# The second addition of the closing sum moved from VectorE to GpSimd for groups 3 to 7

## The diff under test

VectorE keeps the multiply-adds of all groups and the second addition of groups 0 to 2. For groups 3 to 7 it signals `gated` behind the multiply-adds of a half and goes on to the next half without a wait; GpSimd, behind its last store, waits for `gated` and for ScalarE's `scaled` and does the addition of that half, 128 partitions x 512 float32, both inputs and the output in SBUF. It raises `summed`, for which SyncE waits before each output DMA, as VectorE did.

```diff
+OWN_SUMS = 3
+        gated = sem("gated")
         @block.gpsimd
             for lag in (3, 2, 1):
                 store(REST, lag, at_end)
+
+            for g in range(OWN_SUMS, NS):
+                for h in range(2):
+                    po.wait_ge(gated, 2 * (g - OWN_SUMS) + h + 1)
+                    po.wait_ge(scaled, 2 * g + h + 1)
+                    to = res[:, g, h * B // 2:(h + 1) * B // 2, :]
+                    po.tensor_tensor(to, to, yb[g][:, h * B // 2:(h + 1) * B // 2, D:2 * D], ALU.add).then_inc(summed, 1)
         @block.vector
                         ins = ve.scalar_tensor_tensor(res[:, g, b, :], yb[g][:, b, 0:D],
                                                       gate[:, 0, n:n + 1], res[:, g, b, :], ALU.mult, ALU.add)
+                    if g >= OWN_SUMS:
+                        ins.then_inc(gated, 1)
+                        continue
                     after(ins)
                     ve.wait_ge(scaled, 2 * g + h + 1)
                     to = res[:, g, h * B // 2:(h + 1) * B // 2, :]
                     ve.tensor_tensor(to, to, yb[g][:, h * B // 2:(h + 1) * B // 2, D:2 * D], ALU.add).then_inc(summed, 1)
```

## The computation

```python
x = x + gnn(layernorm(x), adj, ...)                 # (8, 1024, 128), float32
xt = layernorm(x).reshape(N, D)
probs = softmax(xt @ Wr + br)
top_p, top_idx = top_k(probs, 2)
weights = top_p / top_p.sum(-1, keepdims=True)
y = gelu((layernorm(xt) * ln_g + ln_b) @ W1[e] + b1[e]) @ W2[e] + b2[e]     # for every expert e
x = x + (weights[:, :, None] * y[top_idx]).sum(axis=1)
```

## Where the time went without the edit

| what | value |
|---|---|
| runs before | 434.65, 429.82, 435.21 us; median 434.65 us |
| profiled execution | 432.6 us, span 430.7 us |
| VectorE busy | 334.1 us (78% of the span), 901 instructions |
| ScalarE busy | 291.4 us (68%) |
| GpSimd busy | 284.2 us (66%), 302 instructions |
| TensorE busy | 296.7 us (69%) |
| closing sum on VectorE | 397.6 to 426.1 us of the span |

### Its profile

How to read it: one execution, slowest core, us unless ns; L and a number is a source line. 1 busy time by engine, 2 the same in 40 slices (tenths; PEclk the granted TensorE clock), 3 DMA queues, 4 the chain that set the end, 5 groups by cost and what they waited for, 6 DMA issues and landing times.

```text
span 430.7 us, 9772 instructions
## 1 busy us (share of the span) xinstructions
PE 296.7 (69%) x2442; PEld 250.5 (58%) x2443; DVE 334.1 (78%) x901; ACT 291.4 (68%) x607; POOL 284.2 (66%) x302
## 2 busy tenths in 40 slices
PE   0564264999497506138779899999999999996000
PEld 0452253898295304027668788888988988985000
DVE  6666947806049759729688889999999999998995
ACT  2574394536930078039588989989999989989660
POOL 2015677777777778776777667777777777786600
PEclk9999999955757555559899999999999999999555
DMA  6899111111111111164554344444444444459989
GB/s 181 217 299 310 40 51 50 54 46 49 55 51 49 58 51 44 49 147 106 125 112 100 82 92 103 98 92 98 92 98 98 98 98 98 92 80 321 337 238 292
DMA packets 101953, 51.16 MB, mean 119 GB/s; under 512 B 64332, under 2 KB 96538, under 8 KB 101926
## 3 DMA queue, kind: packets, MB, share of 16 engines
q1 hardware_dynamic: 93286, 33.99, 33.2%
q0 software_dynamic: 8640, 16.87, 13.2%
HBM read 19.18 MB, written 23.14 MB: 98 GB/s over the span
## 4 chain that ended last, share of the span: by engine, by line
SPq 44%; DVE 19%; PE 17%; issue 9%; DMA 6%; ACT 3%; POOL 0%; POOLq 0%; ACTq 0%; DVEq 0%
SPq L451 21%; SPq L437 10%; SPq L462 8%; PE bank L1239 4%; PE hidden L1248 3%; DVE stats L877 3%; PE hidden L1267 3%; PE hidden L1217 2%; DMA kept<-pool 2%; PE hidden L1206 2%; PE hidden L1226 2%; PE hidden L1225 1%; SPq L472 1%; DMA picked<-shared,kept 1%; DMA rows<-picked 1%
## 5 line engine op out<-in xcount | busy, mean ns | idle before, releaser
L583 POOL DMA_INDIRECT picked<-shared,kept x142 | 148.2, 1044 | 52.3 <-issue 45.9
L533 POOL DMA_INDIRECT pool<-rows,pos x128 | 131.8, 1029 | 64.3 <-issue 36.6
L1333 PE MATMUL hidden<-shared,w1p 128*128 128x256 f16 x852 | 109.2, 276 | 15.9 <-DMA shared<-pool 14.5
L1351 PE MATMUL bank<-w2p,shared 128*128 x568 | 106.6, 274 | 2.0 <-DVE shared L1114 2.0
L1333 PEld LDWEIGHTS hidden<-shared,w1p 128*128 x852 | 80.7, 99 | 33.6 <-issue 23.0
L1356 PE MATMUL bank<-w2p,shared 128*128 x568 | 90.8, 220 | 0.0
L699 ACT ACTIVATE hidden<-hidden,b1T,scl 128x256 f32<-128x256 f32 x142 | 70.5, 533 | 18.4 <-PE hidden L1333 17.4
L699 ACT ACTIVATE shared<-hidden,b1T,scl 128x256 f32<-128x256 f32 x142 | 72.4, 567 | 0.0
L1239 PE MATMUL bank<-ident,xt 128*128 128x128 f32 x64 | 22.8, 460 | 58.1 <-ACT xt L625 58.1
L1351 PEld LDWEIGHTS bank<-w2p,shared 128*128 128x128 f16 x568 | 55.9, 98 | 8.4 <-issue 2.7
L1356 PEld LDWEIGHTS bank<-w2p,shared 128*128 128x128 f16 x568 | 55.7, 98 | 2.5 <-issue 0.4
(11 more groups left out here) (212 smaller groups left out, 375.4 us busy)
## 6 DMA issues: line engine op xcount, KB each, us to landing
res<-in_x_dram SPq DMA_DIRECT2D x8, 512.0 KB, 6.1
rows<-picked SPq DMA_DIRECT2D x8, 512.0 KB, 7.9
out_dram<-res SPq DMA_DIRECT2D x16, 256.0 KB, 4.3
picked<-shared,kept POOLq DMA_INDIRECT x142
w1f<-in_L_ffn_W_dram SPq DMA_DIRECT2D x1, 2048.0 KB, 12.2
w2f<-in_L_ffn_W_dram SPq DMA_DIRECT2D x4, 512.0 KB, 10.6
pool<-rows,pos POOLq DMA_INDIRECT x128, 2.4
w1f<-picked SPq DMA_DIRECT2D x4, 512.0 KB, 6.0
```

Of the source, the lines that this page charges most:

```text
L533: po.indirect_dma_start(pool, bass.IndirectOffsetOnAxis(ap=pos[:, g, b, which:which + 1], axis=0), rows[:, g, b, :], None).then_inc(landed ...
L583: po.indirect_dma_start(picked, bass.IndirectOffsetOnAxis(ap=kept[:, n, a:a + 1], axis=0), ob[:, n, a, :], None, bounds_check=2 * N - 1, o ...
L1333: mm = pe.matmul(o, w1p[:, bass.ds(w + (2 * c + wa) * P, P)], bT[:, k, xa, :], start=(m == 0), stop=(m == 2))
L1351: return pe.matmul(o[:, a * UNIT:(a + 1) * UNIT], hp[:, n % 3, 0, s], w2p[:, bass.ds(w + 2 * c * P, 2 * P)], start=(c == 0 and a == 0), st ...
```

## Timing with the edit

Slower: a run takes 1.2% more time than it did.

The kernel with the change takes 436.87 us (median of 4 runs, 433.83 to 437.13), the kernel before 432.24 us with the run taken beside it (4 runs, 427.41 to 435.21): ratio 1.0123, 95% interval 1.008 to 1.0166. In a second comparison, on the chip of the first four experiments, it was 435.35 us against 430.81 us, ratio 1.0106 (1.0062 to 1.0149). The change costs about 5 us. The ratios compare fast runs alone (those more than 1.5% above the fastest of the same kernel are left out), the medians beside them are of all runs, so the two can differ a little.

A forecast was written before the change was run, and what follows sets the result against it. The closing sum was to set the end, VectorE and GpSimd taking turns on SBUF reads, with output DMAs limiting any gain. An end about 4 us later was held likeliest, giving 438.5 us, range 432 to 443.5 us.

The forecast's parts named there:

- The collision: Closing sum: GpSimd's additions and VectorE's two-tensor multiply-adds alternate on SBUF reads; sum 0.5 to 7.4 us longer, likeliest about 4.
- The size of the turn: Closing sum, ten halves in full alternation: 18.3 us with an addition as on VectorE, 25.2 us with one of twice that.
- An estimate from the Trainium skill: GpSimd's closing addition: a quarter of 4497 ns for 2048 elements, 1.12 us, making the sum 4.8 us later.
- the sum's growth goes to the end in full: End of the closing stage: the sum's lengthening, about 4 us, was added whole to the kernel's time.
- the outputs bound the end: Closing output DMAs: 5.2 MB at 345 GB/s reach 428.2 us plus a landing, so at best 1 to 2 us come off.

The follow-up runs named there:

- the first four experiments: Against the kernel before: multiply-adds' first tensor in PSUM (1.009), GpSimd writing constants (430.77 us), all additions on VectorE (1.0017), the change again unedited (1.0106).

## Review

### Why the prediction was right in its time, and where its reasons fell short

- **The time.** 438.5 us was forecast, 0.9% more than the 434.65 us known then, with 432 to 443.5 us as the range; 436.87 us was measured, ratio 1.0123 (1.008 to 1.0166) to the kernel before. That the two are so close is in good part luck: the forecast put about 4 us into the closing stage, where some 1.3 us were lost, and nothing ahead of it, where most of the loss lies.
- **The collision, right.** The forecast was that GpSimd's additions and VectorE's multiply-adds take turns, since the last stores of GpSimd already ran in VectorE's rhythm. They do: with the change one multiply-add in four takes 1.35 us instead of 0.34 us. With the multiply-adds' first tensor in PSUM none is above 0.351 us, and with GpSimd only writing a constant 32 of them take 8.48 us. So it is two reading engines that exclude each other. The Trainium skill (SBUF — State Buffer, "Who interferes with whom") says that a VectorE instruction with two SBUF inputs contends with a GpSimd instruction that reads SBUF, not with one that only writes it; these traces agree, 1.35 us beside an addition, 0.34 us beside a constant.
- **The size of the turn, roughly right.** Forecast were 1.83 to 2.52 us for a half of a group, its four multiply-adds and its addition in full succession. It was 2.06 us: GpSimd's addition is dear, 1.30 us (1.25 us without the collision) against VectorE's 0.69 us, but only one of the four multiply-adds stands still, and three run in the 0.75 us in which GpSimd waits for its signal. An estimate from the Trainium skill (GPSIMD Engine Reference, "Performance versus the Vector engine"), 1.12 us as a quarter of the time for 2048 elements, came out low against 1.25 us.
- **The step that failed: that the sum's growth goes to the end in full.** The forecast added the sum's whole growth, about 4 us, to the time, with 4.6 us from the last addition to the end as before. The sum grew by 3.1 us (28.5 to 31.6 us), but the outputs' queue ran empty meanwhile and the last landing came 2.8 us after the sum, not 4.6 us. From the sum's start to the span's end it is 34.4 us in both traces of the change, against 33.1 us before (33.3 and 33.4 us in two other traces with all these additions on VectorE): at most 1.3 us, and not 4. The forecast had the reason in hand when it said that the outputs bound the end: with the sum cut to 22 us, by writing constants in place of GpSimd's additions, that stretch still was 33.3 and 32.2 us in two traces.
- **What was missing: a loss ahead of the closing sum.** Most of the 5 us comes from there. With the multiply-adds' first tensor in PSUM, so that the collision is gone and the closing stage as long as before (33.2 us), the kernel with ten additions on GpSimd is still 0.9% slower (1.0053 to 1.0127), 3.4 us by the medians. With all additions on VectorE again and one lone addition of 128 x 1 elements on GpSimd, for which nobody waits, it is 0.54% slower (0.16 to 0.93%), 2.3 us, or 1.45 us by the medians of all runs. Without an addition on GpSimd no loss is seen: ratio 1.0017 (0.999 to 1.0044) with all on VectorE, 0.9989 (0.9953 to 1.0024) with ten written constants in place of the additions. So the main cause of the measured slowdown, 3.4 of some 5 us, is that GpSimd's program holds additions at all; the collision's share is the 1.3 us at the end.
- **How that delays the earlier stages, only in part known.** In all four traces with an addition on GpSimd the shortest indirect send of the first stage takes 963 or 964 ns, in all four without 954 or 955 ns, and the first load of the second stage waits for 112 of them. That this path carries the loss is borne out by a wait of that load for the sends, 3.2 and 3.4 us, in two of the traces with an addition and in none without. The traces of the change itself do not show that wait, and the path was not undone by itself. Why the sends take longer is open. So is whether an addition also makes the first stage's bias matmuls, which end 3.2 us later in some executions of the same program, late more often: a mean granted clock of 0.868 or more, which went with the late ones in the profiles, was seen in 10 of 32 executions with an addition and in 9 of 69 without.
- **The account.** 1.3 us in the closing stage and 3.4 us ahead of it, as with the first tensor in PSUM, are 4.7 us of the 4.5 to 5.3 us measured. The lone addition gives only 1.5 to 2.3 us of the second part. Whether ten additions cost more there than one is not settled, as the intervals overlap (2.3 to 5.5 us and 0.7 to 4.0 us).

### What to carry to other kernels

Before moving work from VectorE to GpSimd, ask whether both would then read SBUF, VectorE two tensors at a time: here such work did not overlap but alternated (2.06 us for a half instead of 1.78 us), and a dearer engine did it. Ask also what ends last in that stretch: here the output DMAs did, and neither 6.5 us less nor 3 us more of arithmetic passed through at its own size. And when the stage that was changed explains only a part of the measured difference, look for the rest in the stages that were not touched, with an experiment that leaves the stage alone.

### What the runs showed of the hardware that was not expected

- With an elementwise addition in GpSimd's program, be it one alone, at the end, on 128 elements, the indirect sends that run some 200 us earlier took about 9 ns longer (963 or 964 ns at the least in four traces, 954 or 955 ns in the four without), and the kernel with the lone one was 0.3% (medians) to 0.5% (ratio) slower. With ten constants written by GpSimd neither was seen, and the indirect stores of the second stage did not change (977 to 982 ns).
- The exclusion is by instruction: a multiply-add of 0.34 us that meets an addition of 1.30 us waits for nearly all of it (1.35 us), and the next three run at full speed.
